# Self-attention's value products of two slots issued together at the end of every odd slot

## The chip, the core and the metric

The kernel runs on one core of a Trainium2 chip. TensorE (PE) multiplies matrices, VectorE (DVE) and ScalarE (ACT) do the element-wise work, GpSimd (POOL) does a part of it, and SyncE (SP) issues most DMAs. Each engine works through its own queue in program order and waits for others at semaphores. The metric is the device time of one execution in microseconds (us), lower is better.

## The reference, cut to what matters

One decoder layer in float32 over 8 batch rows of 128 tokens and 512 features: self-attention, cross-attention over a context, and a small routed layer, each behind a layer norm and with a residual. The change touches self-attention alone:

```python
B, T, N_HEADS, N_KV, HEAD_DIM = 8, 128, 32, 8, 16
q, k = rope(x @ Wq), rope(x @ Wk)          # 32 query heads, 8 key heads of 16 features
v = x @ Wv
scores = einsum('bhqd,bhkd->bhqk', q, k_h) / sqrt(16)   # causal mask, then softmax over k
ctx = einsum('bhqk,bhkd->bhqd', attn, v_h)  # the product that is moved
x = x + ctx @ Wo
```

## The kernel before

Self-attention works batch row by batch row (`r` = 0 to 7). A row is cut into 8 slots (`u` = 0 to 7) of 4 heads each (`UH` = 4), and `n = 8 r + u` counts slots. Each engine has a written-out order of its own, with semaphores between them; no scheduler changes it. A slot passes through these steps:

- PE `scores(u + 2)`, two slots ahead: three float32r matmuls of 128x512 (`product3`, L1191 to L1193), high and low halves of `qT` against the spread keys `kTz`.
- DVE `mask_scores` (L811), ACT `exponentials` (L535), DVE `invert_sums` (L819), POOL `normalise` (L394), which gives `probs`.
- PE `transpose_probs` (L1199), at the start of the slot: four transposes of 128x128. I write T0 to T7 for their starts.
- ACT `take_probsT` (L544) copies them into `probsT[:, u % 2]`, one of two buffers, and raises `pT_ready`. It waits until the products that read this buffer are done (`av_done`).
- PE does other work in between, the fill: projections of the next row (`make_q`, `make_kv`) and keys and values for cross-attention (`make_kx`, `make_vx`, `turn_kx`).
- PE value products (L1313): four float32 matmuls, one for each head, with 32 columns of values `vz` as weights and 128 columns of `probsT` streamed through. Each writes another 32 partitions of `bank[4]`. An even slot starts the sum in its 128 columns, the odd slot behind it adds to the same columns and ends it. `vz` holds even and odd halves of the values.
- PE `scores(u + 2)` stands right behind the value products. In slot 6 it is the first of the next row and also waits for that row's `kTz` and `qT` (`wait_for_row`); DVE makes `kTz_l` (L886) in slot 6, once `scores(7)` has read the old one.
- In slot 7 ACT copies `bank[4]` into `atT` (L600), and PE multiplies it by `wo1` (L1327); DVE adds that to `X` (L895).

Row 7 has no next row to prepare. Its slots are filled with the norm, transposes and tables of the cross stage (`last_row_fill`), and ACT and DVE have more to do in it. The cross stage starts when row 7 is added to `X`.

Of the kernel before, what the change touches and what calls it, by code (L numbers as in the profile page):

```python
# [14 lines left out]
P = 128  # L15
# [4 lines left out]
UH = 4  # L20
NG = 8
GH = 4
# [11 lines left out]
VW = 2 * SD  # L34
# [4 lines left out]
def decoder(nc, x, ctx, pos, mask, wq_s, wk_s, wv_s, wo_s, wq_x, wk_x, wv_x, wo_x,  # L39
# [4 lines left out]
    with ExitStack() as whole:  # L44
        def sem(name):
            return whole.enter_context(nc.semaphore(name))

        def keep(name, shape, dt=F32):
            return whole.enter_context(nc.sbuf_tensor(name, shape, dt))

        bank = [whole.enter_context(nc.psum_tensor(f"bank{i}", [P, 512], F32)) for i in range(8)]
# [19 lines left out]
        probsT = keep("probsT", [P, 2, UH, P])  # L71
# [8 lines left out]
        def one(name, shape, dt=F32):  # L80
            return first.enter_context(nc.sbuf_tensor(name, shape, dt))
# [35 lines left out]
        vz = one("vz", [P, 2 * VHALF])  # L117
# [75 lines left out]
        v_taken, v_ready, kxab_done = sem("v_taken"), sem("v_ready"), sem("kxab_done")  # L193
# [5 lines left out]
        at_ready, o_ps, x1_ready = sem("at_ready"), sem("o_ps"), sem("x1_ready")  # L199
# [3 lines left out]
        prob_ready, pT_ps, pT_ready, av_done = sem("prob_ready"), sem("pT_ps"), sem("pT_ready"), sem("av_done")  # L203
# [14 lines left out]
        ONE, STORE_ONE = 1, 16  # L218
# [953 lines left out]
        def _(pe):  # L1172
# [23 lines left out]
            def transpose_probs(i, n, ps):  # L1196
                pe.wait_ge(prob_ready, ONE + 2 * n + 2)
                for h in range(UH):
                    last = nc.tensor.transpose(ps[:, h * P:(h + 1) * P], probs[:, i, h, :], ident[:])  # L1199
                last.then_inc(pT_ps, 1)  # L1200

            def turn_context(r):
                pe.wait_ge(context_in, 16 * r + 16)
                pe.wait_ge(vx_ready, ONE + 2 * r)
                transpose_chunks(bank[5], cx).then_inc(cxT_ps, 1)

            def turn_x(r, added):

                pe.wait_ge(xn_ready, ONE + r + 1)
                pe.wait_ge(x1_ready, ONE + added)  # L1210
                transpose_chunks(bank[7], xn).then_inc(xnT_ps, 1)

            def make_q(r):
                pe.wait_ge(xnT_hs, ONE + r + 1)
                pe.wait_ge(xnT_ls, ONE + r + 1)
                product3(bank[7][:], [(xnT_h[:, c, :], xnT_l[:, c, :], wq1_h[:, c, :], wq1_l[:, c, :])
                                      for c in range(EC)]).then_inc(q_ps, 1)

            def make_kv(r):
                pe.wait_ge(kxab_done, ONE + 2 * r)  # L1220
                product3(bank[6][:, 0:2 * P], [(xnT_h[:, c, :], xnT_l[:, c, :], wkv1_h[:, c, :], wkv1_l[:, c, :])
                                               for c in range(EC)]).then_inc(kv_ps, 1)

            def turn_k(r):
                pe.wait_ge(kr_ready, ONE + r + 1)
                pe.wait_ge(v_taken, ONE + r + 1)
                nc.tensor.transpose(bank[6][:, 0:P], kr[:], ident[:]).then_inc(kT_ps, 1)

            def turn_q(r):
                pe.wait_ge(qr_ready, ONE + r + 1)  # L1230
                transpose_chunks(bank[7], qr).then_inc(qT_ps, 1)

            def make_kx(r, i):
                if i == 0:
                    pe.wait_ge(cxT_hs, ONE + r + 1)
                    pe.wait_ge(cxT_ls, ONE + r + 1)
                else:
                    pe.wait_ge(kT_ls, ONE + r + 1)
                    pe.wait_ge(kxT_ready, ONE + 2 * r)
                n = slice(i * 512, (i + 1) * 512)  # L1240
                product3(bank[5 + i][:], [(cxT_h[:, c, :], cxT_l[:, c, :], wk2_h[:, c, n], wk2_l[:, c, n])
                                          for c in range(EC)]).then_inc(kx_ps, 1)

            def make_vx(r, i, part=range(EC)):
                if i == 0:
                    wait_for_split(pe, VALUE_W)
                    pe.wait_ge(kxT_ready, ONE + 2 * r + 1)
                else:
                    pe.wait_ge(vx_ready, ONE + 2 * r + 1)
                n = slice(i * 512, (i + 1) * 512)  # L1250
                last = product3(bank[5][:], [(cxT_h[:, c, :], cxT_l[:, c, :], wv2_h[:, c, n], wv2_l[:, c, n])
                                             for c in part], first=(part[0] == 0), final=(part[-1] == EC - 1))
                if part[-1] == EC - 1:
                    last.then_inc(vx_ps, 1)

            def turn_kx(r, i):
                pe.wait_ge(kxr_ready, ONE + 2 * r + i + 1)
                transpose_chunks(bank[5 + i], kxr[:, i]).then_inc(kxT_ps, 1)

            def scores(u):  # L1260

                j, g = u // 2, slice(4 * (u % 2), 4 * (u % 2) + 4)
                product3(bank[u % 2][:], [(qT_h[:, j, :], qT_l[:, j, :], kTz_h[:, g, :], kTz_l[:, g, :])])\
                    .then_inc(s_ready, 1)

            def wait_for_row(r):
                for ready in (qT_hs, qT_ls, kTz_hs, kTz_ls):
                    pe.wait_ge(ready, ONE + r + 1)

            def self_slot(r, u, last, fill=None):  # L1270
                n = r * NU + u
                pe.wait_ge(pT_ready, ONE + r * NU + max(u - 1, 0))
                transpose_probs(u % 2, n, bank[2 + u % 2])
                if u == 0:
                    make_kx(r, 0)
                if u == 1:
                    make_kx(r, 1)
                    if not last:
                        turn_x(r + 1, r)
                if u == 2 and not last:  # L1280
                    make_q(r + 1)
                if u == 3:
                    if not last:
                        make_kv(r + 1)
                    turn_kx(r, 0)
                if u == 4:
                    if not last:
                        turn_k(r + 1)
                    make_vx(r, 0)
                if u == 5:  # L1290
                    if not last:
                        pe.wait_ge(kT_ls, ONE + r + 2)
                    else:
                        pe.wait_ge(tab_ready, 3)
                    turn_kx(r, 1)
                    if not last:
                        turn_q(r + 1)
                if u == 5:
                    make_vx(r, 1, range(0, 1))
                if u == 6:  # L1300
                    make_vx(r, 1, range(1, EC))
                if u == 7 and not last:
                    turn_context(r + 1)
                if fill:
                    fill(u)
                pe.wait_ge(pT_ready, ONE + n + 1)
                if u == 0:
                    pe.wait_ge(v_ready, ONE + r + 1)
                    pe.wait_ge(at_ready, ONE + r)
                j, half = u // 2, u % 2  # L1310
                for i in range(UH):
                    at = half * GH * VW + i * VW
                    done = nc.tensor.matmul(bank[4][i * VW:(i + 1) * VW, j * P:(j + 1) * P], vz[:, at:at + VW],  # L1313
                                            probsT[:, u % 2, i, :], start=(half == 0), stop=(half == 1))
                done.then_inc(av_done, 1)
                if not last or u + 2 < NU:
                    pe.wait_ge(masked, ONE + 2 * n + 2)
                    if u == 6:
                        wait_for_row(r + 1)
                    scores((u + 2) % NU)  # L1320
                if u == 7:
                    pe.wait_ge(wo1_in, 16 * NG)
                    pe.wait_ge(at_ready, ONE + r + 1)
                    if last:
                        pe.wait_ge(xn2T_ls, 5)
                    for j in range(GH):
                        done = nc.tensor.matmul(bank[7][:], atT[:, j, :], wo1[:, j, :], start=(j == 0),  # L1327
                                                stop=(j == GH - 1))
                    done.then_inc(o_ps, 1)
# [11 lines left out]
            for u in range(2):  # L1341
                scores(u)
            wait_for_split(pe, KEY_W)
            self_slot(0, 0, False)
            for r in range(NB - 1):
                for u in range(1, NU):
                    self_slot(r, u, False)
                self_slot(r + 1, 0, False)
# [240 lines left out]
```

## Time and profile before

| | |
|---|---|
| median of 3 runs | 862.95 us (861.61 to 862.97) |
| the profiled execution | 863.7 us, its span 861.9 us |
| PE busy | 805.3 us, 93% of the span |
| DVE busy, ACT busy, POOL busy | 67%, 50%, 46% |
| rows 1 to 6 of self-attention, each | 37.37 us |
| slot 1 of row 0 to the output projection of row 7 | 43.07 us to 335.46 us |

A timeline row has the start of a group of like instructions, the time from its start to its end, the engine, the line of the kernel, the operation with what it writes and reads, and in brackets how long the engine was idle before it and who ended that. PE shows a float32 matmul as two instructions, since it takes two passes: four value products are x8. Matmuls overlap, so the time that one costs PE is the distance between starts, not its length. Idle time in brackets is short of what was lost, because the matmul ahead counts as busy until its modelled end.

### The profile page before, as it was taken

How to read it: one execution, taken by the hardware profiler on the slowest of the kernel's cores; microseconds unless marked ns; L12 is line 12 of the kernel's file. 1: busy time of each engine (PE TensorE's matmuls, PEld its weight loads, DVE VectorE, ACT ScalarE, POOL GpSimd, SP SyncE). 2: the span in 40 equal slices, each digit the busy share in tenths (PEclk: the TensorE clock that was granted, in tenths of full speed). 3: DMA queues.
4: the chain of work that ended last, by engine and by line, in shares of the span. 5: the costliest groups of instructions: out<-in, count | busy, mean ns of one | idle time of the engine just before them, and what ended most of it. 6: DMA issues, size and time to landing. Idle time of an engine off the chain costs nothing.

```text
span 861.9 us, 14722 instructions
## 1 busy us (share of the span) xinstructions
PE 805.3 (93%) x4440; PEld 630.9 (73%) x4440; DVE 574.7 (67%) x2002; ACT 432.1 (50%) x1451; POOL 394.1 (46%) x438
## 2 busy tenths in 40 slices
PE   3599999999999988899999999999999999999997
PEld 2376666757666566678888888888888888888773
DVE  5756564655655564777677777677776676677787
ACT  2665656556565676344444444444444444444642
POOL 6644433434444343555555445455554454554200
PEclk9699999999999999999999999999999999999998
DMA  9621011010110103331211211211210212100002
GB/s 308 178 59 62 28 36 62 2 62 1 62 50 13 50 1 101 95 99 38 69 55 37 76 36 37 87 37 38 86 38 28 84 38 86 38 12 14 2 1 98
DMA packets 49373, 49.63 MB, mean 58 GB/s; under 512 B 2672, under 2 KB 37632, under 8 KB 49296
## 3 DMA queue, kind: packets, MB, share of 16 engines
q1 hardware_dynamic: 48784, 47.56, 18.0%
q0 software_dynamic: 512, 1.14, 0.4%
q8 instruction: 37, 0.61, 0.3%
q14 instruction: 40, 0.33, 0.1%
HBM read 38.20 MB, written 10.49 MB: 56 GB/s over the span
## 4 chain that ended last, share of the span: by engine, by line
PE 82%; DVE 8%; issue 3%; ACT 3%; POOL 2%; DMA 1%; SPq 1%; ACTq 0%; DVEq 0%
PE bank L1191 13%; PE bank L1193 11%; PE bank L1192 11%; PE bank L1470 7%; PE bank L1474 7%; PE bank L1471 7%; PE bank L1410 6%; PE bank L1199 6%; PE bank L1327 3%; PE bank L1313 2%; PE bank L1179 2%; DVE kTz_l L886 2%; PE bank L1503 2%; PE bank L1501 2%; PE bank L1500 2%
## 5 line engine op out<-in xcount | busy, mean ns | idle before, releaser
L394 POOL TENSOR_TENSOR probs<-exps,rsums 128x256 f32<-128x256 f32 x256 | 162.2, 645 | 188.2 <-DVE rsums L819 183.3
L535 ACT ACTIVATE exps<-neg_scores,neg_max 128x128 f32<-128x128 f32 x512 | 199.2, 394 | 14.5 <-DVE neg_max L811 14.4
L1191 PE MATMUL bank<-xn2T_l,wq_h 128*128 128x512 f32 x256 | 105.4, 412 | 1.5 <-DVE X L895 0.8
L732 ACT CAST pT_h<-bank 128x512 fp32r<-128x512 f32 x64 | 37.4, 584 | 136.8 <-PE bank L1199 136.8
L1470 PE MATMUL bank<-wo_l,oT_h 128*128 128x512 f32 x256 | 100.4, 392 | 0.3 <-issue 0.3
L1193 PE MATMUL bank<-xn2T_h,wq_l 128*128 128x512 f32 x256 | 100.2, 391 | 0.0
L1192 PE MATMUL bank<-xn2T_h,wq_h 128*128 128x512 f32 x256 | 99.8, 390 | 0.0
L1471 PE MATMUL bank<-wo_h,oT_h 128*128 128x512 f32 x256 | 99.7, 389 | 0.0
L535 ACT ACTIVATION_READ_ACCUMULATOR exps<-neg_scores,neg_max 128x1 f32 x512 | 97.5, 190 | 0.0
L819 DVE RECIPROCAL rsums<-sums 128x2 f32<-128x2 f32 x256 | 35.6, 160 | 92.4 <-ACT exps L535 89.8
L736 ACT CAST oT_h<-bank 128x512 fp32r<-128x512 f32 x64 | 37.7, 589 | 114.8 <-PE bank L1503 114.8
L468 POOL TENSOR_TENSOR Q<-ra,rb 128x512 f32<-128x512 f32 x64 | 83.9, 1310 | 17.7 <-DVE rb L1006 17.7
L1199 PEld LDWEIGHTS bank<-ident,probs 128*128 128x128 f32 x512 | 62.1, 142 | 39.2 <-issue 27.6
L1199 PE MATMUL bank<-ident,probs 128*128 128x128 f32 x512 | 77.9, 275 | 13.3 <-POOL probs L394 12.6
L455 POOL TENSOR_TENSOR wq_l<-ring,wq_h 128x512 fp32r<-128x512 f32 x32 | 41.2, 1287 | 94.3 <-ACT wq_h L664 94.3
L544 ACT COPY probsT<-bank 128x512 f32<-128x512 f32 x64 | 37.6, 587 | 92.7 <-PE bank L1199 92.7
L455 POOL TENSOR_TENSOR wo_l<-ring,wo_h 128x512 fp32r<-128x512 f32 x32 | 41.2, 1287 | 86.0 <-ACT wo_h L664 86.0
L811 DVE CUSTOM_DVE_ANT_0 neg_scores<-bank,causal 128x128 f32<-128x128 f32 x256 | 58.8, 286 | 22.6 <-PE bank L1193 22.6
L1004 DVE TENSOR_TENSOR ra<-bank,table 128x512 f32<-128x512 f32 x64 | 44.3, 691 | 44.1 <-PE bank L1193 44.0
L834 DVE TENSOR_TENSOR oT_l<-bank,oT_h 128x512 fp32r<-128x512 f32 x64 | 44.3, 692 | 41.8 <-ACT oT_h L736 41.5
L1410 PE MATMUL bank<-k_g,Q 128*128 128x128 f32 x512 | 67.8, 275 | 1.5 <-POOL Q L468 1.5
L1474 PE MATMUL bank<-wo_h,oT_l 128*128 128x512 f32 x256 | 68.6, 390 | 0.0
(174 smaller groups left out, 1764.0 us busy)
## 6 DMA issues: line engine op xcount, KB each, us to landing
ring<-in_L_xattn_Wq SPq DMA_DIRECT2D x32, 256.0 KB, 2.8
ring<-in_L_xattn_Wo SPq DMA_DIRECT2D x32, 256.0 KB, 2.7
k_cross<-kxT SPq DMA_DIRECT2D x8, 512.0 KB, 3.2
v_cross<-vx SPq DMA_DIRECT2D x8, 512.0 KB, 2.6
k_g<-k_cross SPq DMA_DIRECT2D x8, 512.0 KB, 4.1
v_in<-v_cross SPq DMA_DIRECT2D x8, 512.0 KB, 5.6
X<-in_x SPq DMA_DIRECT2D x8, 256.0 KB, 9.6
cx<-in_ctx SPq DMA_DIRECT2D x8, 256.0 KB, 2.7
```

The source lines that it names most:

```text
L394: nc.gpsimd.tensor_tensor(probs[:, i, h], exps[:, i, h], rsums[:, i, h].unsqueeze(2).to_broadcast([P, UH // 2, P]), ALU.mult)\
L455: nc.gpsimd.tensor_tensor(to, piece, as_read(high), ALU.subtract).then_inc(ring_l, 1)
L468: nc.gpsimd.tensor_tensor(Q[:, head, half * HALF_TOK:(half + 1) * HALF_TOK], ra[:, i], rb[:, i], ALU.add).then_inc(q_ready, 1)
L535: last = nc.scalar.activation(exps[:, i, h, :], neg_scores[:, i, h, :], ACT.Exp, bias=neg_max[:, i, h:h + 1], scale=-1.0, accum_out=sums[: ...
L1191: nc.tensor.matmul(ps, a_h, b_l, start=(first and t == 0), stop=False)
L1192: nc.tensor.matmul(ps, a_h, b_h, start=False, stop=False)
L1193: last = nc.tensor.matmul(ps, a_l, b_h, start=False, stop=(final and t == len(terms) - 1))
L1199: last = nc.tensor.transpose(ps[:, h * P:(h + 1) * P], probs[:, i, h, :], ident[:])
L1410: last = nc.tensor.matmul(bank[2 + b % 2][:, h * P:(h + 1) * P], Q[:, h, b * P:(b + 1) * P], k_g[:, i, b * P:(b + 1) * P], start=True, sto ...
L1470: nc.tensor.matmul(bank[7][:], oT_h[:, h, :], wo_l[:, i, h, :], start=(h == 0), stop=False)
L1471: nc.tensor.matmul(bank[7][:], oT_h[:, h, :], wo_h[:, i, h, :], start=False, stop=False)
L1474: last = nc.tensor.matmul(bank[7][:], oT_l[:, h, :], wo_h[:, i, h, :], start=False, stop=(h == GH - 1))
```

## The change

The value products of an even slot are no longer issued in that slot. The odd slot waits for its `pT_ready` as before and then issues eight products: the four of the even half, then the four of the odd half, with `av_done` raised once behind each four. The waits for `v_ready` and `at_ready`, which stood in slot 0, stand in slot 1. Everything else, on PE and on the other engines, keeps its order.

```diff
-                pe.wait_ge(pT_ready, ONE + n + 1)
-                if u == 0:
-                    pe.wait_ge(v_ready, ONE + r + 1)
-                    pe.wait_ge(at_ready, ONE + r)
-                j, half = u // 2, u % 2
-                for i in range(UH):
-                    at = half * GH * VW + i * VW
-                    done = nc.tensor.matmul(bank[4][i * VW:(i + 1) * VW, j * P:(j + 1) * P], vz[:, at:at + VW],
-                                            probsT[:, u % 2, i, :], start=(half == 0), stop=(half == 1))
-                done.then_inc(av_done, 1)
+                if u % 2:
+                    pe.wait_ge(pT_ready, ONE + n + 1)
+                    if u == 1:
+                        pe.wait_ge(v_ready, ONE + r + 1)
+                        pe.wait_ge(at_ready, ONE + r)
+                    j = u // 2
+                    for half in range(2):
+                        for i in range(UH):
+                            at = half * GH * VW + i * VW
+                            done = nc.tensor.matmul(bank[4][i * VW:(i + 1) * VW, j * P:(j + 1) * P],
+                                                    vz[:, at:at + VW], probsT[:, half, i, :], start=(half == 0),
+                                                    stop=(half == 1))
+                        done.then_inc(av_done, 1)
```

PE in slot 0, at the end of the fill (`wk`, `cxT`: `make_kx`); `kTz`, `qT` are `scores`:

```order
 L1192 MATMUL bank<-wk_h,cxT_h 128x512
 L1193 MATMUL bank<-wk_h,cxT_l 128x512
-L1313 MATMUL bank<-probsT,vz 32x128 x4
 L1191 MATMUL bank<-kTz_l,qT_h 128x512
 L1192 MATMUL bank<-kTz_h,qT_h 128x512
```

The scores now follow the fill directly; so it is in slots 2, 4 and 6.

PE in slot 3, at the end of the fill (`wkv`: `make_kv`; `kxr`: `turn_kx`):

```order
 L1193 MATMUL bank<-wkv_h,xnT_l 128x256
 L1179 MATMUL bank<-ident,kxr 128x128 x4
-L1313 MATMUL bank<-probsT,vz 32x128 x4
+L1315 MATMUL bank<-probsT,vz 32x128 x8
 L1191 MATMUL bank<-kTz_l,qT_h 128x512
 L1192 MATMUL bank<-kTz_h,qT_h 128x512
```

Eight products stand where four stood, ahead of the scores; so it is in slots 1, 5 and 7.

## Rows read from the trace of the kernel before

**Rows 1.** Windows: length, busy time of each engine (instructions), granted clock, DMA; rows 3, 7

```profile
151.33:188.69 37.36, 35.69 (x222) 24.80 (x221) 21.27 (x105) 21.89 (x84) 15.49 (x20) 1.00 0.11 36
300.80:338.90 38.10, 33.35 (x223) 23.46 (x221) 21.01 (x89) 30.07 (x91) 17.38 (x20) 1.00 0.09 29
```

**Rows 2.** Waits of PE, 41 to 338 us: waiter, releaser, us, times, longest

```profile
PE bank L1199 <- POOL probs L394: 8.0, 17, 1.0
```

**Rows 3.** Timeline, PE, end of slot 0 of row 3

```profile
154.34 0.40 PE L1193 MATMUL bank<-wk_h,cxT_l 128*128 128x512 f32 x1
154.67 0.43 PE L1313 MATMUL bank<-probsT,vz 128*32 128x128 f32 x8
155.02 0.50 PE L1191 MATMUL bank<-kTz_l,qT_h 128*128 128x512 f32 x1
155.36 0.39 PE L1192 MATMUL bank<-kTz_h,qT_h 128*128 128x512 f32 x1
155.59 0.39 PE L1193 MATMUL bank<-kTz_h,qT_l 128*128 128x512 f32 x1
155.82 0.60 PE L1199 MATMUL bank<-ident,probs 128*128 128x128 f32 x4
```

**Rows 4.** The same, asked at 155.00 us: those still running

```profile
154.80 0.29 PE L1313 MATMUL bank<-probsT,vz 128*32 128x128 f32 x4
```

**Rows 5.** Timeline, DVE and PE, start of slot 2 of row 3

```profile
160.52 0.68 DVE L834 TENSOR_TENSOR xnT_l<-bank,xnT_h 128x512 fp32r<-128x512 f32 x1
...
160.73 0.60 PE L1199 MATMUL bank<-ident,probs 128*128 128x128 f32 x4
161.35 0.47 PE L1191 MATMUL bank<-wq_l,xnT_h 128*128 128x512 f32 x1
```

**Rows 6.** Timeline, PE, DVE, ACT and POOL, slots 3 and 4 of row 3

```profile
165.40 0.60 PE L1199 MATMUL bank<-ident,probs 128*128 128x128 f32 x4
...
168.72 0.40 PE L1193 MATMUL bank<-kTz_h,qT_l 128*128 128x512 f32 x1
169.20 0.63 PE L1199 MATMUL bank<-ident,probs 128*128 128x128 f32 x4
...
173.92 0.60 PE L1199 MATMUL bank<-ident,probs 128*128 128x128 f32 x4
...
165.62 0.28 DVE L811 CUSTOM_DVE_ANT_0 neg_scores<-bank,causal 128x128 f32<-128x128 f32 x1
...
166.51 0.41 ACT L535 ACTIVATE exps<-neg_scores,neg_max 128x128 f32<-128x128 f32 x1
...
167.74 1.32 POOL L394 TENSOR_TENSOR probs<-exps,rsums 128x256 f32<-128x256 f32 x2 [0.66 <-DVE rsums L819]
171.57 1.32 POOL L394 TENSOR_TENSOR probs<-exps,rsums 128x256 f32<-128x256 f32 x2 [2.51 <-DVE rsums L819]
```

**Rows 7.** Timeline, PE and DVE, slots 5 to 7 of row 3

```profile
176.38 0.50 PE L1191 MATMUL bank<-kTz_l,qT_h 128*128 128x512 f32 x1
...
177.72 0.63 PE L1199 MATMUL bank<-ident,probs 128*128 128x128 f32 x4 [0.38 <-POOL probs L394]
...
182.66 0.63 PE L1199 MATMUL bank<-ident,probs 128*128 128x128 f32 x4 [0.41 <-POOL probs L394]
...
178.23 2.29 DVE L886 TENSOR_TENSOR kTz_l<-kT_l,rows 128x1024 fp32r<-128x1024 f32 x1
```

**Rows 8.** Timeline, DVE and PE, slots 0 and 2 of row 0

```profile
42.38 1.21 DVE L834 TENSOR_TENSOR wv_l<-kxT,wv_h 128x1024 fp32r<-128x1024 f32 x1
...
49.23 0.47 PE L1191 MATMUL bank<-wq_l,xnT_h 128*128 128x512 f32 x1 [0.31 <-DVE xnT_l L834]
```

**Rows 9.** Timeline, PE, row 7

```profile
315.12 0.63 PE L1199 MATMUL bank<-ident,probs 128*128 128x128 f32 x4 [1.01 <-POOL probs L394]
...
328.57 0.63 PE L1199 MATMUL bank<-ident,probs 128*128 128x128 f32 x4 [0.60 <-POOL probs L394]
...
335.46 3.67 PE L1327 MATMUL bank<-wo,atT 128*128 128x512 f32 x8 [0.75 <-issue]
```

## The prediction, made before the changed kernel ran

> **What bounds the kernel now.** I first read the windows, one for each row of self-attention. Rows 1 to 6 all take 37.37 us; in row 3 PE is busy for 35.69 of 37.36 us, at the full granted clock, and no other engine is busy for more than 21.89 [rows 1]. So PE bounds these rows, with small waits in them. The waits of PE say which: mostly the transposes of probabilities wait for POOL, 8.0 us in 17 places [rows 2]. That is the softmax chain. The time for which a PE instruction counts is therefore decided place by place: does a wait follow that swallows it? The timelines of row 3 answer that, slot by slot. Rows 1 to 6 repeat it to 0.01 us. Row 0 and row 7 are read apart.
>
> **What a group of value products costs.** In slot 0 the last matmul of the fill starts at 154.34, the products at 154.67, the scores at 155.02, their second matmul at 155.36 and the third at 155.59 [rows 3]. Two matmuls of 512 columns in a row stand 0.23 us apart (155.36 to 155.59). From the fill's last matmul to the scores' second it is 1.02 us; without the products it would be 2 x 0.23 = 0.46. The group costs **0.56 us**. Little of that is streaming: of its eight passes four start at 154.67 and four at 154.80 [rows 3, 4], so the four heads run side by side and a pass of all four takes 0.13. The rest, 0.56 - 2 x 0.13 = 0.30, is lost on the way into the 32-column form (154.34 + 0.23 = 154.57 to 154.67) and out of it.
> The Trainium skill (TensorEngine Tiling (Array Packing), Key Properties) has it that a change of tiling mode drains TensorE, while tiles of one mode run in parallel; the gaps agree.
>
> **Removed: the group of an even slot.** Bounds 0.45 us (0.33 - 0.23 ahead of it and 0.35 up to the scores, if the slow first matmul of the scores, 0.34 instead of 0.23, were their own) and 0.56. I take 0.56, since that slow matmul stands right behind the products.
>
> **Added: a second set of four behind the first, in the odd slot.** No row shows two sets in a row. The nearest is the second pass of the set itself, 0.13 behind the first with fresh weights: two more passes are 0.13 x 2 = **0.27 us**. Lower bound 0.21: four transposes, also 128 columns, take 0.60 us and a single pass 0.29 [rows 3, 4], so one is worth (0.60 - 0.29) / 3 = 0.10. Upper bound 0.56, the price of a whole group. I take 0.27, because the form doesn't change between the sets.
>
> **Waits.** The even slots lose a wait for `pT_ready` that cost nothing, as the fill hid the copy. The odd slots keep theirs. ACT's copy into `probsT` needs the products of two slots earlier; they now end at most one slot later, still ahead of the transposes that it waits for anyway, so nothing new is queued behind it. DVE, POOL and SP keep their order.
>
> **One row, slot by slot** (row 3; shifts against before):
> - Slot 0: T1 moves from 155.82 to 155.26, **-0.56**. The chain allows it: the hand-off from POOL to PE is 169.20 - 167.74 - 1.32 = 0.14, and from transposes to the next ones possible it takes 169.20 to 171.57 + 1.32 + 0.14 = 173.03, 3.83 us [rows 6]; the slot keeps 155.82 - 151.33 - 0.56 = 3.93.
> - Slot 1: T2 at -0.56 + 0.27 = -0.29. But `make_q` behind it was held by `xnT_l`: it starts 161.35 - 160.73 = 0.62 after T2, where four transposes of 0.10 need about 0.4 (an estimate), so some 0.25 is lost [rows 5]. `xnT_l` follows the keys made before the products, so it moves by -0.56, and `make_q` by -0.55. The second set is **hidden here**.
> - Slot 2: another -0.56: T3 at -1.11, 164.29. The chain would allow 160.44 + 3.83 = 164.27. Just so.
> - Slot 3: PE was free at 168.72 + 0.23 = 168.95 and T4 came at 169.20 [rows 6]. Now PE is free at 168.95 - 1.11 + 0.27 = 168.11. The probabilities: DVE masks slot 4 at 165.62 behind the rotation of `make_q`'s result, which moves by -0.55 only, to 165.07. The first exponential needs two heads of 0.28 and a hand-off, an estimated 0.59: 165.66, against 166.51 before. So T4 moves by **-0.85**; the slot gives back 0.26.
> - Slot 4: **-0.56**: T5 at -1.41. Its 173.92 - 169.20 - 0.56 = 4.16 us are more than the chain's 3.83.
> - Slot 5: T6 is held by the chain, before and after (177.72 - 173.92 = 3.80 [rows 6, 7]), so T6 stays at -1.41. But `scores(7)`, at 176.38, comes behind the products: -1.41 + 0.27 = -1.14.
> - Slot 6: once `scores(7)` is done DVE spreads `kTz_l` (178.23, 2.29 us) and only then inverts the sums; PE waits for that in the next row's scores and at T7 [rows 7]. So T7 moves like `scores(7)`, **-1.14**, and the 0.56 saved in slot 6 turns into a longer wait.
> - Slot 7: the copy to `atT` and the output projection come 0.27 later: **-0.87** for the row.
>
> **Rows 0 and 7.** In row 0 DVE still splits weights at 42.38, and `make_q` waits for it at 49.23 [rows 8]: slots 0 and 1 change nothing. The rest gives -0.56 + 0.26 - 0.56 + 0.27 + 0.27 = -0.32. In row 7 three transposes wait for POOL by 0.60 to 1.01 us (315.12 the first, 328.57 the last) [rows 9]: slots 2 and 6 save nothing, the sets of slots 1, 3 and 5 cost nothing but some 0.06 each in slots 1 and 5 where a copy or a table load is late next. -0.56 + 0.06 - 0.56 + 0.06 + 0.27 (slot 7, ahead of 335.46) = -0.73. All that follows hangs on row 7's output, and no clock or DMA in it depends on the rows.
>
> **The sum:** -0.32 - 6 x 0.87 - 0.73 = -6.27 us. Against the profiled execution, 863.7 (span 861.9 and 1.8 around it), that is 857.4; the median of the runs lies 0.75 lower: **856.7 us**, -0.7%. Bounds: with 0.21 for the second set slots 5 and 7 gain 0.06 each, 8 rows, -1.0: 855.7. With 0.36 slots 1, 5 and 7 lose 0.09 each, +2.0; with 0.45 saved instead of 0.56 three slots a row lose 0.11, +2.4; both together 861.1. I expect at most one of them.
>
> **Rivals.**
> - *The chain takes part of it.* Slot 2 has 0.02 us of room, slot 0 0.10, slot 4 0.33. If ACT or DVE comes 0.3 late in the closer packing, slots 2 and 0 give back 0.28 + 0.20, over 7 rows 3.4: 860.1. For it: 17 waits for POOL already. Against: a POOL busy for 15.49 and an ACT that is busy for 21.89 of 37.36 us. 0.10.
> - *The second set waits for the first to leave the array before it loads weights.* Then its first pass starts a pass length (0.29 [rows 4]) and a load (some 0.10, as ahead of 154.67) after 154.80 rather than 0.13: 0.39 + 0.13 = 0.52 for the set. Slots 1, 5 and 7 lose 0.25 each, rows 1 to 6 end at -0.12, row 0 at +0.18, row 7 at -0.48: -1.0, 861.9. Against: the passes at 154.80 started with fresh weights while those of 154.67 still ran. 0.09. The Trainium skill (TensorE: Matmul & The Clock Gate, The mechanism) says that a weight load overlaps running matmuls only where the row group differs, and these share all rows; its other sentence there lets loads into the background buffer go ahead, which is what rows 3 and 4 look like.
> - *Slower: the second set's four run one behind another*, since they add to the cells that the first set writes. Eight passes of 0.10 to 0.13 are 0.86 or more. Slots 1, 3, 5, 7 then lose 0.60, 0.35, 0.59, 0.59 against my sum: rows 1 to 6 at +1.25, rows 0 and 7 at +1.5 and -0.1: +9, 872. Against it: the two passes of a set add to the same cells at 0.13. The change turns from gain to loss at 0.55 for the set. 0.04.
> - *The waits give way too*, and slots 3 or 6 gain as well: one more slot of 0.26 for each row, below 854.5. 0.03.
>
> **Chances.** The forecast, 854.5 to 860.6, has 0.74. About 0.2% (1.7 us) is what a measurement can tell here. Faster: 0.74 + 0.10 + 0.03 = 0.87; the same 0.09, the weight rival; slower 0.04. The range 854.5 to 860.8 leaves out the last three and the corner where both bounds meet.
>
> **What would show it.** Rows 1 to 6 at 36.5 us each. In an even slot the scores start 0.23 behind the fill. In an odd slot x16 passes, in four groups 0.13 apart, 0.62 from their start to the scores'. T4 to T5 4.16. In slot 6 a PE wait of about 1.1 ahead of the next row's scores. The forecast is wrong if the four groups are not 0.13 apart, or if transposes of slots 1, 3 or 5 begin to wait for POOL.

## The result, and the profile after

The changed kernel takes 853.75 us in the median of 4 runs (853.66 to 854.20), the kernel before 862.6 us in 4 runs beside it (861.61 to 862.97). The ratio is 0.9903, with a 95% interval from 0.9891 to 0.9916. The forecast had the sign and most of the mechanism, but 856.7 us and a lower end of 854.5: the gain was larger than the range allowed.

The window of row 3 of the changed kernel, which answers to [rows 1] (columns as there):

```profile
148.01:184.38 36.37, 34.39 (x222) 25.29 (x221) 21.15 (x104) 22.11 (x84) 15.51 (x20) 1.00 0.11 37
```

A row of self-attention takes 36.37 us instead of 37.36. PE is busy 1.30 us less, so 0.3 us of that has turned into waiting. The waits of PE, against [rows 2] (waiter, releaser, us in total, times, longest):

```profile
PE bank L1191 <- DVE kTz_l L886: 7.5, 7, 1.2
PE bank L1199 <- POOL probs L394: 6.8, 18, 1.6
```

In slot 6 of seven rows the scores of the next row wait 7.5 us in all for DVE's low keys. The same seven scores waited before too, for less, and there the profile named no engine:

```profile
PE bank L1191 <- issue: 3.7, 7, 0.5
```

The 3.8 us more, 0.54 a row, are what became of the products removed from slot 6. Ahead of T6 the wait for POOL is 0.21 us shorter than before (0.17 after 0.38), which leaves the 0.3 of the whole row.

An even slot in the timeline, PE, slot 0 of row 3, against [rows 3], and an odd one, slot 1:

```profile
151.00 0.40 PE L1193 MATMUL bank<-wk_h,cxT_l 128*128 128x512 f32 x1
151.24 0.39 PE L1191 MATMUL bank<-kTz_l,qT_h 128*128 128x512 f32 x1
151.47 0.40 PE L1192 MATMUL bank<-kTz_h,qT_h 128*128 128x512 f32 x1
...
155.69 0.64 PE L1315 MATMUL bank<-probsT,vz 128*32 128x128 f32 x16
156.27 0.50 PE L1191 MATMUL bank<-kTz_l,qT_h 128*128 128x512 f32 x1
```

From the fill's last matmul to the scores' second it is now 151.47 - 151.00 = 0.47 us, where it was 1.02: the group did cost 0.55 to 0.56, way in and way out included. In the odd slot the products and the scores stand 0.58 apart, where one group had 0.35 to 0.36: **the second set costs 0.22 us**, not 0.27. Asked at later moments, as in [rows 4], the trace gives the starts of the four passes, 155.69, 155.82, 155.93 and 156.04; the last of them, asked at 156.25 us:

```profile
156.04 0.29 PE L1315 MATMUL bank<-probsT,vz 128*32 128x128 f32 x4
```

So the first two passes are 0.13 apart, as before, and the others 0.11. The prediction had named "not 0.13 apart" as a sign that it was wrong.

Slot by slot, from the starts of the transposes T0 to T7 in the timelines of row 3 (before: 151.33, 155.82, 160.73, 165.40, 169.20, 173.92, 177.72, 182.66, next row 188.69; after: 148.01, 151.93, 157.07, 161.00, 165.06, 169.23, 173.03, 178.13, 184.38), each counted from its own T0:

| | T1 | T2 | T3 | T4 | T5 | T6 | T7 | next T0 |
|---|---|---|---|---|---|---|---|---|
| forecast shift, us | -0.56 | -0.29 | -1.11 | -0.85 | -1.41 | -1.41 | -1.14 | -0.87 |
| measured shift, us | -0.57 | -0.34 | -1.08 | -0.82 | -1.37 | -1.37 | -1.21 | -0.99 |

Up to T6 the ledger holds to 0.05 us. The two steps behind it are the ones that are off.

### The profile page after: what moved, and what is told of

It reads as the page before. It is cut to its first block, busy times and chain, and to the rows that moved or that the text cites. A ratio compares the mean times of both kernels' runs of the same rounds, so it can differ in the third digit from the quotient of the medians.

```text
span 851.9 us, 14722 instructions
## 1 busy us (share of the span) xinstructions
PE 793.5 (93%) x4440; PEld 633.5 (74%) x4440; DVE 573.5 (67%) x2002; ACT 433.4 (51%) x1451; POOL 393.7 (46%) x438
## 3 DMA queue, kind: packets, MB, share of 16 engines
q0 software_dynamic: 512, 1.14, 0.4%
## 4 chain that ended last, share of the span: by engine, by line
PE 82%; DVE 8%; ACT 3%; issue 3%; POOL 2%; DMA 1%; SPq 1%; DVEq 0%; ACTq 0%
PE bank L1191 12%; PE bank L1193 12%; PE bank L1192 11%; PE bank L1477 7%; PE bank L1473 7%; PE bank L1474 7%; PE bank L1413 6%; PE bank L1199 6%; PE bank L1330 3%; PE bank L1315 2%; DVE kTz_l L886 2%; PE bank L1179 2%; PE bank L1506 2%; PE bank L1504 2%; PE bank L1503 2%
## 5 line engine op out<-in xcount | busy, mean ns | idle before, releaser
L819 DVE RECIPROCAL rsums<-sums 128x2 f32<-128x2 f32 x256 | 35.5, 160 | 91.3 <-ACT exps L535 89.1
```

## Where the 10 us of the two traces went

The spans are 861.9 and 851.9 us. From the first transposes of probabilities to the output projection of row 7 the timelines give 335.46 - 36.33 = 299.13 and 327.24 - 35.47 = 291.77: **7.36 us** in self-attention (row 0 0.44, rows 1 to 6 6.03, row 7 0.89). From there to the tail nothing differs, 491.2 us in both. The other 2.6 us lie outside: 0.86 ahead of the first changed instruction and 1.8 in the tail. The windows of the last stretch, which begins with the same transposes, of before and of after (the column ahead of the last two is the granted clock):

```profile
826.70:861.90 35.20, 27.28 (x120) 17.41 (x118) 27.08 (x78) 12.58 (x22) 0.00 (x0) 0.88 0.16 60
```

```profile
818.50:851.90 33.40, 25.00 (x120) 16.05 (x118) 27.08 (x78) 12.38 (x22) 0.00 (x0) 1.00 0.17 63
```

The work is the same and the clock is not: part of the tail before ran at 1.2 GHz. Is that the change's doing? That was the first question.

## Experiments

### Are start and tail part of the change?

Both kernels again, with nothing changed: before once more, for its trace, and after twice more, each time with a trace and beside new runs of before.

> The unchanged kernel before, for a second trace. In the traces so far the changed kernel is 8.2 us ahead by the start of row 1 of the cross stage, of which 0.86 us stand already at the first transposes of probabilities, ahead of any changed instruction, and another 1.8 us appear in the last 35 us, where the kernel before has a stretch of half clock and the changed one has not. If these two are the chip's clock phase and not the change, this trace shows the start (36.33 us before, 35.47 after) or the tail (35.2 us before against 33.4 after, from the last marked transposes to the end) moved by some tenths to 2 us, with rows 1 to 6 at 37.37 us each. If the change makes them, this trace repeats 36.33 and 35.2.

> The changed kernel once more, against the kernel before, to bound the size. Slot by slot account with 0.22 us for the second set (read from the trace after): rows 1 to 6 6.04, row 7 0.9, row 0 0.4 faster: 7.4 us, ratio 0.9915. If start and tail belong to the change too: 8.9 to 10 us, ratio 0.989. Rows 1 to 6 at 36.36 us each again.

> The changed kernel once more beside the last, to bound the size of the change. Ledger: 7.4 us in the rows; ratio 0.991 to 0.992. Rows 1 to 6 at 36.36 us, row 0 at 39.8, row 7 up to the output projection at 33.8. Start and tail as the clock falls.

| | first transposes at | row 3 | last stretch | time |
|---|---|---|---|---|
| before | 36.33 | 37.36 | 35.2 | 862.6 median |
| before, again | 36.12 | 37.36 | 34.4 | 862.62, one run |
| after | 35.47 | 36.37 | 33.4 | 853.75 median |
| after, again | 34.06 | 36.36 | 33.4 | 854.04 median, ratio 0.9920 (0.9904 to 0.9936) |
| after, third | 33.96 | 36.38 | 34.7 | 853.29 median, ratio 0.9910 (0.9895 to 0.9925) |

Row 3 repeats to 0.02 us, and rows 1 to 6 to 0.05. Start and tail don't: the last stretch of the changed kernel took 34.7 us the third time, at this clock:

```profile
816.90:851.60 34.70, 26.40 (x120) 16.35 (x118) 27.22 (x78) 12.38 (x22) 0.00 (x0) 0.95 0.16 61
```

So the tail follows the clock, in both kernels (before, again had 34.4 us at 0.92). The start does not: in after and in after, again the granted clock is 0.50 from 22.5 to 39.0 us alike, and yet the first transposes stand at 35.47 and 34.06. On the chain that ends there the load of the weights `Wk` for cross-attention lands at 22.15 in the one and at 20.82 in the other, and from there it takes 13.3 and 13.2 us. After, third has another chain; what set its start is open. The start is before any changed instruction, and over all traces of this study, the ones below too, it lies anywhere between 33.5 and 36.6 us; two changed versions below start at 36.61 and 35.37. Whether the changed program draws an early start more often than the old one can't be told from so few traces. Three paired measurements put the ratio between 0.9903 and 0.9920 with overlapping intervals (8.9, 7.1 and 8.4 us between the medians); the 7.4 us of the rows are 0.9915.

### The price of the second set

Leave the even half out, or issue it twice (cut to the loop; the flags and the counts of `av_done` follow it):

```diff
-                    for half in range(2):
+                    for half in range(1, 2):
```

```diff
-                    for half in range(2):
+                    for k, half in enumerate((0, 0, 1)):
```

> The changed kernel with the even half of the value products left out altogether; the odd slot issues its own four alone. It prices the second set. Ledger with a set of 0.22 us: slot 7 gains 0.22, slot 1 nothing (make_q is held by xnT_l), slot 3 nothing (the transposes of slot 4 are held by the mask), slot 5 gains 0.17 (only what scores(7) is late behind POOL's normalise(6)): rows 1 to 6 at 36.36 - 0.39 = 35.98 us. Rival as predicted: scores(7) sets slot 6 in full and the set costs 0.27: 0.27 + 0.27 = 0.54, 35.8 us. Rival, all PE work counts: 4 x 0.22, 35.5 us.

> The changed kernel with the even set issued twice in each odd slot (the first result is overwritten), three sets instead of two. From the products' start to the scores' start 0.58 + 0.22 = 0.80 us. Ledger: slot 1 +0.19, slot 3 0, slot 5 +0.22, slot 7 +0.22: rows 1 to 6 at 36.36 + 0.63 = 36.99 us. If a set behind another costs a whole group (0.56) 37.9 or more; if it costs nothing beyond the change of form 36.36.

Three sets, PE in slot 1:

```profile
156.58 0.86 PE L1315 MATMUL bank<-probsT,vz 128*32 128x128 f32 x24
157.37 0.50 PE L1191 MATMUL bank<-kTz_l,qT_h 128*128 128x512 f32 x1
```

0.35 to 0.36, 0.58 and 0.79 us from the products to the scores with one, two and three sets: each further set is 0.21 to 0.22, a straight line. Without the even half rows 1 to 6 take 35.93 to 36.00 us, with three sets 36.98 to 36.99 in the rows at full clock; 35.98 and 36.99 were expected. Without the even half T2 of row 3 moves by another 0.22 and T3 by nothing (8.84 against 9.06 us, then 12.99 in both; in other rows T3 moves by up to 0.05): slot 1 hides the set, as predicted. A third set moves T3 by 0.17, so the room in slot 1 is about 0.27 us, of which the prediction had 0.25. The rivals of a set that waits for the first to leave (0.52) or runs head by head (0.86) are out.

The whole kernels took 852.29 and 860.78 us, 862.41 before beside them, one run each. Three of the six rows with three sets took 1.1 to 1.2 us more; see the last section.

### Is it the 32-column form?

One float32 product with 128 weight columns in place of the four with 32:

```diff
-                for i in range(UH):
-                    at = half * GH * VW + i * VW
-                    done = nc.tensor.matmul(bank[4][i * VW:(i + 1) * VW, j * P:(j + 1) * P], vz[:, at:at + VW],
-                                            probsT[:, u % 2, i, :], start=(half == 0), stop=(half == 1))
+                at = half * GH * VW
+                done = nc.tensor.matmul(bank[4][:, j * P:(j + 1) * P], vz[:, at:at + P],
+                                        probsT[:, u % 2, 0, :], start=(half == 0), stop=(half == 1))
```

> The kernel before with each group of four 32-column products replaced by one float32 product with 128 columns of vz as weights and head 0's probsT streamed through; the heads' own sums are left out. It separates streaming from the change of form. Theory: the group costs 0.56 us, of which 0.22 are its two passes and 0.34 the way into and out of the 32-column form, so from the last matmul of the fill to the second of the scores the 1.02 us fall to 0.46 + 0.22 = 0.68; rows 1 to 6 gain 0.34 in slots 0, 2, 4 and 7 and little in the others, some 36.0 us. Rival, the 0.34 are the price of float32 after float32r, whatever the form: 1.02 and 37.37 stay.

```profile
149.94 0.40 PE L1193 MATMUL bank<-wk_h,cxT_l 128*128 128x512 f32 x1
150.17 0.38 PE L1312 MATMUL bank<-probsT,vz 128*128 128x128 f32 x2
150.31 0.47 PE L1191 MATMUL bank<-kTz_l,qT_h 128*128 128x512 f32 x1
150.63 0.39 PE L1192 MATMUL bank<-kTz_h,qT_h 128*128 128x512 f32 x1
```

0.69 us from fill to the scores' second matmul, where the four narrow ones had 1.02 and none 0.47. Two float32 passes cost 0.22 by themselves; 0.33 us is the way into and out of the narrow form. That is what pairing saves. The number of instructions is not the reason: the group has eight where the wide product has two, but a further set, also of eight, costs no more than the two wide passes. The Trainium skill (TensorEngine Tiling (Array Packing), Key Properties) says that a change of tiling mode drains the engine and a change of tile within a mode does not; this case puts 0.33 us on the one and nothing beyond the 0.22 of streaming on the other. Whether the 0.33 goes into a drain or into first weights that can't be loaded ahead, no run separates.

The row falls to 36.43 only, not 36.0. Up to T7 it is near the expectation, 0.97 us gained where slots 0, 2 and 4 should give 1.02. Slot 7 is what missed: it should have gained 0.34 and lost 0.04. There the output projection waits for ACT's copy of `bank[4]`, which starts as soon as the products end and takes 0.59 us; from the products to the projection it is 1.26 us, 1.22 before. The way out of the narrow form is not on that path. The kernel took 854.08 us, 861.64 before beside it, one run each.

### What sets slot 6

The prediction had `scores(7)` set slot 6. The trace after shows POOL and DVE in slot 6 of row 3 (timelines):

```profile
173.01 1.90 POOL L411 TENSOR_TENSOR kTz_h<-kT_h,rows 128x1024 fp32r<-128x1024 f32 x1
```

```profile
173.75 2.24 DVE L886 TENSOR_TENSOR kTz_l<-kT_l,rows 128x1024 fp32r<-128x1024 f32 x1
```

and of before, with DVE's line in [rows 7]:

```profile
177.54 1.90 POOL L411 TENSOR_TENSOR kTz_h<-kT_h,rows 128x1024 fp32r<-128x1024 f32 x1
```

POOL ends at 174.91 and DVE at 175.99; before, 179.44 and 180.52. Both times DVE ends 1.08 us behind POOL, and POOL starts when its `normalise(6)` ends or, if that is later, when `scores(7)` is done. The new theory: before, `normalise(6)` is last, and `scores(7)` has a little room, so the second set of slot 5 costs less than its 0.22. The starts bear it out: the last matmul of `scores(7)` ends at 172.86 after, 0.15 ahead of POOL's spread, and at 177.34 before, 0.20 ahead of it. The trace of the kernel without the even half fits: its T6 to T7 is 4.94 us again, so the set cost 0.16 there. Two kernels put only one pair together (the cuts of code from here on are against the changed kernel, shortened):

```diff
-                if u % 2:
-                    pe.wait_ge(pT_ready, ONE + n + 1)
...
+                due = {0: [], 1: [0, 1]}[u % 2] if u // 2 in (2,) else [u % 2]
+                if due:
+                    products(due)
```

(`products` issues the halves in the list; `(3,)` instead of `(2,)` pairs slots 6 and 7.)

> The kernel before with only slots 4 and 5 paired. It tells what sets slot 6. The prediction's step: scores(7) of slot 5 sets it, so the row gains 0.56 - 0.22 = 0.34: 37.03 us. New theory: POOL's spread of kTz_h sets it, which begins when both normalise(6) and scores(7) are done, and DVE's kTz_l ends 1.08 us behind it whenever it starts; normalise(6) moves by -0.56, scores(7) ends 0.12 later than that: the row gains 0.44, 36.93 us. T6 to T7 4.94 before becomes 5.06.

> The kernel before with only slots 6 and 7 paired. Ledger: the 0.56 us saved in slot 6 turn into waiting, slot 7 pays the second set: rows 1 to 6 at 37.37 + 0.22 = 37.59 us, slower than before. Rival, all PE work counts: 37.37 - 0.56 + 0.22 = 37.03.

Pairing 6 and 7 alone makes rows 1 to 6 **slower**, 37.60 to 37.62 us against 37.37: T6 to T7 stays at 4.94, so slot 6 gives nothing, and slot 7 pays 0.22. The kernel took 864.84 us, 862.41 before beside it, one run each. Pairing 4 and 5 alone (858.64 us, one run) lands at 36.98 in row 3, between the 36.93 of the new theory and the 37.03 of the old one. T6 to T7 grows from 4.94 to 5.10, so the set of 0.22 costs 0.16 to 0.17 there: `scores(7)` had some 0.05 us of room, not 0.10. That POOL has its say is settled by the next kernels rather than by this one.

### Products behind scores(7)

If `scores(7)` matters in slot 5, issue it first; and leave slots 6 and 7 unpaired. In the second kernel 6 and 7 stay paired.

```diff
-                due = ...; products(due)
-                scores((u + 2) % NU)
+                if due and u != 5:
+                    products(due)
+                scores((u + 2) % NU)
+                if due and u == 5:
+                    products(due)
```

> The changed kernel with two differences: in slot 5 the eight products stand behind scores(7) instead of ahead of it, and slots 6 and 7 are not paired (the even half is issued in slot 6, where PE waits 1.05 us anyway). Theory of the ledger: scores(7) of slot 5 sets slot 6 and 7 through DVE's spread of the keys, so it gains the 0.67 us from the products' start to the scores' start and the gap ahead of them; slot 7 gains the 0.21 of the second set: rows 1 to 6 at 36.36 - 0.67 - 0.21 = 35.5 us, the whole at some 847.5 us, faster than both. Rival, PE work counts alone wherever it stands: only order changes in slot 5, nothing gained there, and the extra way into and out of the 32-column form in slot 6 costs 0.34: rows at 36.5 us or more, 854 to 855 us. Rival, chain: the products now stand ahead of the transposes of slot 6, which have 0.28 us of room; if they take it, 0.3 us of each row comes back: 850 us.

> As the run before, but slots 6 and 7 stay paired: the order in slot 5 alone. Ledger: rows 1 to 6 at 36.36 - 0.67 = 35.7 us, 849 us. Rival, PE work counts alone: 36.36, 853.7 us.

851.58 us (ratio 0.9886, 0.9866 to 0.9907) and 853.28 us (0.9906, 0.9885 to 0.9927), row 3 at 35.98 and 36.21. The expected 35.5 and 35.7 were wrong: `scores(7)` started 0.68 us earlier and only 0.17 of it arrived. T6 did not move (25.01 us behind T0, 25.02 in the changed kernel), so the rival that the products take the room of its transposes is out. In the first of the two, slot 6 shows why so little arrived:

```profile
172.86 1.90 POOL L411 TENSOR_TENSOR kTz_h<-kT_h,rows 128x1024 fp32r<-128x1024 f32 x1
```

```profile
173.01 2.83 DVE L886 TENSOR_TENSOR kTz_l<-kT_l,rows 128x1024 fp32r<-128x1024 f32 x1
```

DVE starts 0.15 us behind POOL instead of 0.74, takes 2.83 us instead of 2.24, and ends at 175.84, 1.08 behind POOL's 174.76 once more. T6 to T7 is back at 4.94, the value before.

### Does DVE stand still while POOL works?

Both kernels here start from the first of the two above. One cuts POOL's spread from 8 groups to one; the other, a real version, moves it to DVE and takes it out of POOL's slot 6:

```diff
-                nc.gpsimd.tensor_tensor(kTz_h[:], ...to_broadcast([P, NG, P]),
+                ng = NG if r == 0 else 1
+                nc.gpsimd.tensor_tensor(kTz_h[:, 0:ng], ...to_broadcast([P, ng, P]),
```

```diff
-                if u == 6 and not last:
-                    spread_keys_high(r + 1)
...
                 dve.wait_ge(s_ready, ONE + r * NU)
+                if r:
+                    nc.vector.tensor_tensor(kTz_h[:], as_read(kT_h[:]).unsqueeze(1).to_broadcast([P, NG, P]),
+                                            rows[:].unsqueeze(2).to_broadcast([P, NG, P]), ALU.mult).then_inc(kTz_hs, 1)
```

> The kernel with late products in slot 5 and slots 6, 7 unpaired, with POOL's spread of kTz_h cut from 8 groups to 1 for rows 1 to 7 (seven eighths of the high keys stay those of row 0). It asks whether DVE's kTz_l stands still while POOL's runs. Theory: yes, kTz_l needs 1.08 us by itself and always ends 1.08 us after POOL's (2.29 us before, 2.24 after, 2.83 in late_5); with a short POOL operation it takes 1.1 to 1.3 us, T6 to T7 falls from 4.94 to about 4.4 us and the row from 36.00 to 35.4. Rival, DVE's 2.3 us are its own work on 1024 columns: kTz_l stays at 2.2 us or more and T6 to T7 at 4.9.

> The kernel with late products in slot 5 and slots 6, 7 unpaired, with the spread of kTz_h for rows 1 to 7 moved from POOL to DVE, right ahead of kTz_l. If DVE stands still while POOL's spread runs, the two take 1.90 + 1.08 = 2.98 us in a row; on DVE alone 2 x 1.08 = 2.2 us, from the end of the mask. The spread of kTz_l then ends about 0.65 us earlier, T6 to T7 falls from 4.94 to 4.3 to 4.4 us, rows 1 to 6 from 36.00 to 35.4 us, the whole to some 4 us under that kernel: 847 us, faster than both kernels. Rival, they did run side by side and DVE now does twice the work: T6 to T7 grows to 7 us, rows at 38, 864 us.

With the short operation on POOL, in slot 6 of row 3:

```profile
168.91 0.40 POOL L412 TENSOR_TENSOR kTz_h<-kT_h,rows 128x128 fp32r<-128x128 f32 x1
```

```profile
169.06 1.33 DVE L888 TENSOR_TENSOR kTz_l<-kT_l,rows 128x1024 fp32r<-128x1024 f32 x1
```

POOL ends at 169.31, DVE at 170.39: 1.08 again. DVE's operation is unchanged and takes 1.33 us instead of 2.83. T6 to T7 falls to 4.31 us and the row to 35.35 (845.57 us in one run; its keys are not the right ones). With both spreads on DVE:

```profile
169.11 1.22 DVE L885 TENSOR_TENSOR kTz_h<-kT_h,rows 128x1024 fp32r<-128x1024 f32 x1
170.25 1.22 DVE L887 TENSOR_TENSOR kTz_l<-kT_l,rows 128x1024 fp32r<-128x1024 f32 x1
```

Done at 171.47, 2.36 us after the start, where POOL and DVE together needed 2.98. T6 to T7 is 4.47 us, the row 35.52, and the kernel takes **847.23 us** (846.70 to 847.76), ratio 0.9836 (0.9822 to 0.9849): faster than the kernel before, and than the changed one beside it (853.29). The Trainium skill (SBUF — State Buffer, SBUF: two separate sides) has this rule: a DVE operation with two inputs in SBUF and a GpSimd operation that reads SBUF share a port pair as an exclusive lock, and the one that comes second stands still. The four cases above with both engines at work agree: before, after, the late products and the short spread overlap by 1.21, 1.16, 1.75 and 0.25 us, and DVE always ends 1.08 behind POOL. POOL was first in each; no run here shows DVE first.

## Why the prediction was right or wrong

The sign and the ledger of the row were right. Three steps failed: the size of the second set, `scores(7)` as what sets slot 6, and "all that follows hangs on row 7's output", which put the change of everything outside self-attention at nothing. It was the third that carried the time out of the range: the 7.36 us that self-attention gave would have made 855.6 us of 862.95, inside it.

- *The group of an even slot costs 0.56 us*: right. 1.02 to 0.47 us in the timeline, and the wide product splits it into 0.22 of streaming and 0.33 of form.
- *The second set costs 0.27*: mis-sized. It is 0.22. I took the 0.13 between the first and second pass of a group twice; in fact it is 0.11 for each pass behind them. The lower bound, 0.21 from the transposes, was the right neighbour: their passes also follow each other without a break. The first pass pitch of a group may still carry some of the way in; no run separates that.
- *Slots 0, 2 and 4 gain in full, slot 1 hides its set, slot 3 gives 0.26 back*: right, the shifts counted from T0 to 0.05 us. The removal of the set (T3 unmoved at 12.99) shows the hiding. T3 to T4 is 4.06 us with one, two and three sets, so slot 3 hides its set too.
- *The chain allows slot 2 by 0.02*: not put to the test. T2 came 0.05 earlier and T3 0.03 later than forecast, so T2 to T3 is 3.93, 0.10 more than the 3.83 of the chain. The rival in which the chain takes 3.4 us of the gain did not come.
- *`scores(7)` sets slot 6 in full*: this step failed. Before, POOL's `normalise(6)` was last, and DVE's spread ends 1.08 us behind POOL's whenever it starts. I had read [rows 7] as DVE working for 2.29 us; alone it needs 1.22. `scores(7)` moved by 1.16, near the forecast 1.14, but T7 by 1.21: of the 0.22 of the set only 0.16 to 0.17 arrived. Here the error was small and in the kernel's favour, as the second set made `scores(7)` the last after all, by about 0.17 us; as a base for the next step it was bad, and the expectation for late products in slot 5 missed by 0.5 us a row because of it.
- *Slot 6 saves nothing, slot 7 pays the set*: right. Of the two kernels with late products the one that leaves 6 and 7 unpaired is 0.2 a row faster, and pairing them alone is a loss.
- *Row 0, -0.32, and row 7, -0.73*: -0.44 and -0.89. Row 0 has the same two differences as rows 1 to 6. In row 7 the sets of slots 1 and 5 cost nothing (T7 at -1.11, two groups of 0.56) where I had put 0.06 each for copies, and slot 7 paid 0.22.
- *The sum*: -6.27 forecast, -7.36 in the traces. Rows 1 to 6 gave 6.03 where 5.22 was forecast; that is 0.81 of the 1.09 (in row 3 0.12: 0.05 in slot 7, 0.07 at T7). Row 0 is 0.12 and row 7 0.16. The upper end of the range stands once as 860.6 and once as 860.8, and eight passes of 0.10 to 0.13 are 0.80 to 1.04 us, not "0.86 or more"; nothing hangs on either.
- *Everything outside self-attention keeps its time*: wrong as a bound. Start and tail differ between traces of one kernel by 1 to 2 us, the tail through the clock, the start in part through a load of weights, and in the pair of traces on record they added 2.6 us to the gain (1.5 us in the medians). I had read the clock only for rows 1 to 7, where it was 1.00, and had left this spread out of the range. It went the kernel's way in this pair by chance, as far as the runs tell: the three paired measurements lie at 0.9903, 0.9920 and 0.9910, and the first, at 8.9 us, is the largest.

## What to carry to other kernels

A group of narrow matmuls between wide ones can cost more for the way in and out (0.33 us here) than for its work (0.22): price the change of form by the distance from the last wide matmul to the second wide one behind it, and put groups together. But spend the gain where it counts: in the slot that an outside chain sets, pairing only moves work to where it is paid for, and one pair by itself made every row 0.23 to 0.25 us slower. When a DVE operation looks long, see what POOL does beside it: if its end stands at a fixed distance behind POOL's end whatever its start, it is waiting and not working.

## What the runs showed of the hardware

From row 1 to row 7 the granted clock was 1.00 in every trace but one. In the kernel with three sets PE idles 1.27 us in slot 6 and 0.40 ahead of T7, and in three of the six middle rows the clock fell to 1.2 GHz from T7 on:

```profile
178.06 0.47 PE L1191 MATMUL bank<-kTz_l,qT_h 128*128 128x512 f32 x1 [1.27 <-DVE kTz_l L886]
...
179.40 1.08 PE L1199 MATMUL bank<-ident,probs 128*128 128x128 f32 x4 [0.40 <-POOL probs L394]
```

The four transposes take 1.08 us instead of 0.63, and the row 38.1 to 38.2 instead of 37.0. The other three rows had the same two waits and kept the clock. In the changed kernel, with 1.05 us in the same place, it happened in none of the three traces. The two kernels differ in the wait and in the third set; which of them matters is not shown.

Stretches at half clock also fell late in the cross stage, ahead of the last stretch, in five of the fourteen traces (one of after, again: 804.00 to 807.40 at 0.50). Each made the time from row 7's output projection to the last stretch 492.3 us instead of 491.2. In each PE had just waited 1.72 us for ACT; the nine other traces have the same wait and no fall there, with no difference in the program. So one kernel's time moves by 1.1 us for nothing that it does.
